# A gated cross-attention and LUT-FFN kernel: GpSimd's first leaves, its adding DMAs and ScalarE's order from unit 8 are moved

**Trace summary.** The page is one execution under the profiler, slowest core; times in us unless marked ns, Lnnn a source line. Parts: engine busy times, 40 slices in busy tenths (PEclk is TensorE's granted clock), DMA queues, the critical chain, the costliest instruction groups (busy, mean ns, idle before and its releaser), DMA issues.

```text
span 231.3 us, 3233 instructions; the slowest of 8 cores (227.9 to 231.3 us)
## 1 busy us (share of the span) xinstructions
PE 195.2 (84%) x1122; PEld 111.4 (48%) x1122; DVE 197.4 (85%) x303; ACT 143.9 (62%) x152; POOL 168.9 (73%) x157
## 2 busy tenths in 40 slices
PE   0003979999998897999979899986999999999994
PEld 0002555453544353465968588442545454555441
DVE  4898899996697896899899999988879999999901
ACT  8428696998798839699554557742593635453230
POOL 8593099983999999389699998673939597886000
PEclk9999999999999999999999999997999999999999
DMA  5999989899999980000001000001010001102011
GB/s 84 307 331 316 342 255 287 212 245 282 323 303 334 310 222 4 1 3 0 3 0 48 0 0 3 0 5 41 3 48 0 0 3 45 44 1 92 3 45 45
DMA packets 14660, 26.56 MB, mean 115 GB/s; under 512 B 2864, under 2 KB 3888, under 8 KB 14128
## 3 DMA queue, kind: packets, MB, share of 16 engines
q1 hardware_dynamic: 13488, 24.19, 33.6%
q0 software_dynamic: 1152, 2.10, 4.9%
HBM read 22.09 MB, written 2.10 MB: 105 GB/s over the span
## 4 chain that ended last, share of the span: by engine, by line
PE 38%; DVE 17%; DMA 16%; ACT 10%; POOL 9%; issue 6%; SPq 1%; ACTq 0%; DVEq 0%; POOLq 0%
DMA area<-ctx 13%; PE acc L1078 9%; PE acc L1080 8%; PE acc L1079 8%; POOL leaf L363 8%; DVE leaf L782 7%; PE acc L1043 5%; DVE st L817 4%; DMA xs<-x 4%; ACT area L495 4%; PE tp L967 3%; PE tp L974 2%; ACT unread L519 2%; ACT leaf L453 2%; POOL q_area L399 2%
## 5 line engine op out<-in xcount | busy, mean ns | idle before, releaser
L363 POOL TENSOR_SCALAR leaf<-b,lutd,lut 128x1024 f32<-128x1024 uint8 x113 | 136.8, 1431 | 26.6 <-DVE leaf L782 23.5
L782 DVE COPY_PREDICATED leaf<-mk,leaf 128x1024 f32<-128x1024 uint8 (+2 forms) x120 | 143.4, 1239 | 11.3 <-POOL leaf L363 4.8
L1043 PE MATMUL acc<-area,q_area 128*128 128x512 f16 x256 | 62.0, 387 | 1.5 <-ACT area L495 1.4
L1043 PEld LDWEIGHTS acc<-area,q_area 128*128 128x128 f16 x256 | 25.0, 99 | 31.0 <-ACT area L495 3.2
L495 ACT ACTIVATE area<-area,par,der 128x2048 uint8<-128x2048 f32 x16 | 33.4, 2094 | 7.4 <-DMA area<-ctx 7.4
L1078 PE MATMUL acc<-area 128*128 128x512 f16 x64 | 24.3, 379 | 0.0
L1080 PE MATMUL acc<-area 128*128 128x512 f16 x64 | 24.3, 379 | 0.0
L1079 PE MATMUL acc<-area 128*128 128x512 f16 x64 | 24.2, 379 | 0.0
L524 ACT ACTIVATE area<-tp 128x1024 f16<-128x1024 f32 (+2 forms) x10 | 8.5, 852 | 21.1 <-PE tp L967 21.1
L453 ACT ACTIVATE leaf<-b,lut,lutd 128x1024 f32<-128x1024 uint8 x15 | 17.8, 1237 | 4.1 <-DVE b L748 2.8
L938 PE MATMUL acc<-ident,area 128*128 128x128 f16 x32 | 3.1, 266 | 18.8 <-ACT area L466 18.8
(11 more groups left out here) (124 smaller groups left out, 270.0 us busy)
## 6 DMA issues: line engine op xcount, KB each, us to landing
area<-ctx SPq DMA_DIRECT2D x16, 1024.0 KB, 12.9
xs<-x SPq DMA_DIRECT2D x4, 1024.0 KB, 13.3
xs<-wT_lower POOLq DMA_DIRECT2D x8, 256.0 KB, 9.2
out<-q_area SPq DMA_DIRECT2D x8, 256.0 KB, 2.0
qw<-planes SPq DMA_DIRECT2D x4, 256.0 KB, 8.6
lut<-lut SPq DMA_DIRECT2D x1, 64.0 KB, 4.0
par<-par SPq DMA_DIRECT2D x1, 3.0 KB, 2.9
bia<-bias SPq DMA_DIRECT2D x1, 4.0 KB, 15.1
```

The lines of the kernel that those rows point to most:

```text
L363: G.tensor_scalar(leaf[:, i] if i else first_leaf(n), b0_bytes(n), lutd[:, n // 2, i:i + 1], lut[:, n // 2, 2 * i:2 * i + 1], ALU.mult, AL ...
L782: V.copy_predicated(L[dst][:, part], mk_bytes[:, bit - 1, part], L[src][:, part]).then_inc(selected, 1)
L1043: last = T.matmul(bank(c, t), q1T[:, t, k], q2[:, c % 2, k], start=k == 0, stop=k == KT - 1)
```

**Timings so far.**

| | before |
|---|---|
| median of 3 runs | 232.97 us (232.93 to 236.58) |
| profiled execution, time / span of its slowest core | 233.12 us / 231.3 us |
| spans of the 8 cores | 227.9 to 231.3 us |
| PE busy | 195.2 us (84%) |
| DVE busy | 197.4 us (85%) |
| POOL busy | 168.9 us (73%) |
| ACT busy | 143.9 us (62%) |
| HBM read, written | 22.09 MB, 2.10 MB |

**Task.**

```python
def _L0_xattn_ref(x1, x2, ...):            # x1 = layernorm(x), x2 = ctx
    q1 = fake_quant(x1, x1_scale, x1_zp)   # round to 0..255, minus the zero point, times the scale
    q2 = fake_quant(x2, x2_scale, x2_zp)
    return jnp.matmul(q1, q2)

def _L0_ffn_ref(x, qweight, lut4, lut8, bias):
    e = jnp.linalg.norm(x, axis=-1) * 1.0 + 0.0
    mask = e > 64.0
    w_l = dequant_kbit(qweight, lut4, 4)   # each weight: 4 bit planes give an index into a row's 16 values
    w_h = dequant_kbit(qweight, lut8, 8)
    y = jnp.where(mask[..., None], x @ w_h.T, x @ w_l.T) + bias
    return y

x = x + jnp.tanh(g_xattn[0]) * _L0_xattn_ref(_layernorm(x), ctx, ...)     # x (2,1024,2048), ctx (2,2048,2048)
x = x + jnp.tanh(g_ffn[0]) * _L0_ffn_ref(_layernorm(x), ...)
```

**Modification.** POOL makes the first leaf of units 1, 2 and 3 right after unit 0's leaves and before its share of quantizing x (`scale`). The adding DMAs are issued after later leaves of a unit, and the memory in which POOL's DMA descriptors are written grows from 1024 to 8192. DVE makes four more selection steps before its first additions and one fewer at two later places. ACT quantizes piece 3 of ctx chunk 0 before `r_high`, takes the root of the second pair before `w_high(4)`, and from unit 8 on has a written-out order in place of `unit_step`, in which the leaves of unit 10 and `w_high(8)` come before `x1_copy(4)`. POOL adds x1 to output tiles 2 and 3 one unit earlier, and to tile 4 before unit 15.

```diff
-ROWS_AFTER = {(6, 1): (0, 1), (6, 2): (2, 3), (7, 2): (4, 5, 6, 7)}
+ROWS_AFTER = {(6, 1): (0, 1), (6, 2): (2, 3), (7, 1): (4, 5, 6, 7)}
-LAND_AFTER = {(2, 3): ((0, 0), (0, 1)), (2, 5): ((0, 2), (0, 3)), (3, 2): ((1, 0), (1, 1)), (4, 4): ((1, 2), (1, 3))}
-OUT_ADD_BEFORE = {11: 0, 12: 1, 14: 2, 15: 3}
+LAND_AFTER = {(2, 5): ((0, 0), (0, 1)), (2, 6): ((0, 2), (0, 3)), (3, 4): ((1, 0), (1, 1)), (4, 6): ((1, 2), (1, 3))}
+OUT_ADD_BEFORE = {11: 0, 12: 1, 13: 2, 14: 3, 15: 4}
...
-X1_OUT_AFTER = {8: (6, 7)}
-EARLY = 12
-Y_AFTER = {6: 0, 7: 1, 9: 2, 10: 3, 12: 4, 13: 5}
+OUTS_BY_POOL = 6
...
+FIRST_LEAVES_AHEAD = (1, 2, 3)
...
 def pool_leaves(n):
-    return [i for i, _ in LEAF_ORDER if i not in act_leaves(n)]
+    return [i for i, _ in LEAF_ORDER if i not in act_leaves(n) and not (i == 0 and n in FIRST_LEAVES_AHEAD)]
...
# POOL
                     leaf_made(n, i)
-                    if (n, a) == (1, 0):
-                        scale(NT - 1)
...
             leaves(0)
             zero_points()
+            for n in FIRST_LEAVES_AHEAD:
+                leaf_made(n, 0)
+            scale(NT - 1)
             for n in range(1, UNITS):
                 if n in OUT_ADD_BEFORE:
                     out_add(OUT_ADD_BEFORE[n])
                 leaves(n)
...
# ACT
-                for i in act_leaves(n)[::-1]:
+                for i in act_leaves(n):
...
             ctx_scale(0, 2)
+            ctx_scale(0, 3)
             r_high()
-            ctx_scale(0, 3)
             r_low()
...
             x1_square(3, 1)
+            root(5, slice(2, 4))
             w_high(4)
-            root(5, slice(2, 4))
             w_low(4)
...
             w_high(7)
             y_scale(1)
             w_low(7)
+            leaves(10)
+            w_high(8)
             x1_copy(4)
             x1_copy(5)
-            for n in range(2 * PAIRED, LAST - 1):
-                unit_step(n)
+            w_low(8)
+            leaves(11)
+            y_scale(2)
+            x1_copy(6)
+            x1_copy(7)
+            w_high(9)
+            w_low(9)
+            leaves(12)
+            y_scale(3)
+            w_high(10)
+            w_low(10)
+            leaves(13)
+            w_high(11)
+            w_low(11)
+            y_scale(4)
+            leaves(14)
+            w_high(12)
+            w_low(12)
+            y_scale(5)
+            leaves(15)
+            w_high(13)
+            w_low(13)
             w_high(LAST - 1)
...
# DVE
-            some(14)
+            some(18)
             x1_chunk(2, PAIRS[0])
             some(9)
             x1_chunk(3, PAIRS[0])
             mean_n(PAIRS[0])
             some(1)
             normal_n(4, PAIRS[0], lambda: some(1))
             x1_chunk(2, PAIRS[1])
-            some(5)
+            some(4)
             x1_add(3, 2)
             some(2)
             x1_add(3, 3)
             mean_n(PAIRS[1])
-            some(2)
+            some(1)
             normal_n(5, PAIRS[1], lambda: None)
...
-    nc = bacc.Bacc("TRN2", target_bir_lowering=False, num_devices=CORES, dynamic_dma_scratch_size=1024)
+    nc = bacc.Bacc("TRN2", target_bir_lowering=False, num_devices=CORES, dynamic_dma_scratch_size=8192)
```

More of the change, by code:

```diff
@@ L94, in pool_leaves @@
 def pool_leaves(n):
-    return [i for i, _ in LEAF_ORDER if i not in act_leaves(n)]
+    return [i for i, _ in LEAF_ORDER if i not in act_leaves(n) and not (i == 0 and n in FIRST_LEAVES_AHEAD)]
 def act_made(n, i):
-    return sum(len(act_leaves(m)) for m in range(n)) + act_leaves(n)[::-1].index(i) + 1
+    return sum(len(act_leaves(m)) for m in range(n)) + act_leaves(n).index(i) + 1
+POOL_ORDER = ([(0, i) for i in pool_leaves(0)] + [(n, 0) for n in FIRST_LEAVES_AHEAD] +
+              [(n, i) for n in range(1, UNITS) for i in pool_leaves(n)])
 def pool_made(n, i):
-    return sum(len(pool_leaves(m)) for m in range(n)) + pool_leaves(n).index(i) + 1
+    return POOL_ORDER.index((n, i)) + 1
 class Count:
@@ L331, in _ @@
             for o in range(OT):
-                if o < len(Y_AFTER):
+                if o < OUTS_BY_POOL:
                     sp.wait_ge(y_ready, o + 1)
                 else:
-                    sp.wait_ge(y_last, o - len(Y_AFTER) + 1)
+                    sp.wait_ge(y_last, o - OUTS_BY_POOL + 1)
                 sp.dma_start(out[o * P:(o + 1) * P, :], o_st[:, o % 2]).then_inc(out_done[o % 2], 16)
@@ L430, in _ @@
                 leaves(n)
-            for o in range(len(OUT_ADD_BEFORE), len(Y_AFTER)):
+            for o in range(len(OUT_ADD_BEFORE), OUTS_BY_POOL):
                 out_add(o)
@@ L528, in w_low @@
                 A.activation(w_blocks(n, v, 1), w_banks(v), ACT.Copy).then_inc(w_out, (v.stop - v.start) // 2)
[L530 to L542, removed]
             def y_scale(o):
@@ L916, in _ @@
                 pass
-            for o in range(len(Y_AFTER), OT):
+            for o in range(OUTS_BY_POOL, OT):
                 dve.wait_ge(f_done, o + 1)
```

**After the run.** The edit saved 3.3% of the run time.

The changed kernel takes 225.30 us (median; the kernel before beside it 232.93 us). The ratio is 0.9674 with a 95% interval of 0.9635 to 0.9713: 7.6 us less, faster. (Single executions in which the cores of one die ran at a lower clock, of 252 to 257 us, are left out of all ratios.)

The account below looks back on a forecast made before the run. The prediction took PE to set the end from about 88 us on, once the last ctx piece is in. Gains of 4.4 (unit 8) + 1.2 (second norm) + 0.6 (ctx piece 3) = 6.2 us gave 226.8 us, range 223.8 to 229.8.

Parts of the forecast that it names:

- PE's wait of 2.89 us: At unit 8 in the FFN: PE's wait for ACT's high half goes whole, 2.89 us of the 4.4 us.
- The lower clock behind the wait: Over the 20 us at unit 8's wait: granted clock 0.91, about 1.8 us of full speed, most of it regained.
- DVE must come forward: Later in the FFN: DVE, busy 19.66 of 20 us, keeps up; steps moved ahead give it over 2 us more.
- POOL's and DVE's idle time in the ctx stage: Ctx stage: POOL's 3.54 us and DVE's 3.90 us go, off the path, paying for DVE's four extra steps.
- The second norm's rows 1.2 us sooner: Second norm: two DVE steps taken out bring its rows forward, for which POOL waited 1.05 us; 1.2 us gained.
- ctx piece 3 quantized sooner: Ctx stage: quantizing ctx piece 3 sooner gains 0.6 us.
- The strongest way to the other side: Ctx stage: adding DMAs crowd the stream, last piece some 10 us later, 238 us; slower by over 2% had chance 0.04.

**Why the prediction was right, and which terms were mis-sized.**

The main cause of the 7.6 us is ACT's order at unit 8, where the FFN is bound by PE. Before, ACT copied x1 for tiles 4 and 5 first, for which it sat idle 4.11 us, then made two leaves in 2.37 us, and only then took the high half that PE waited for. With that one exchange alone in the kernel before, the stretch from the high half of unit 7 to that of unit 9 takes 17.8 us on every core in place of 20.85 to 22.5 us, and the kernel 229.2 us in place of 233.0 (3.6 us less, with 1.0 to 6.2 us in the interval).

- **PE's wait of 2.89 us goes whole.** Right. With everything from unit 8 on alone changed, the kernel took 227.8 us; that stretch was 3.4 us shorter on cores whose clock had not fallen. The term was 0.5 us short: PE's smaller waits at its subtractions (3.6 us in all, not 2.9) went too, 0.36 us of them by the rest of the order.
- **The lower clock behind the wait, 1.8 us, goes too.** Right for the core that set the time, and sized well: where the clock fell the stretch took 1.6 us more. But it had fallen on four of eight cores only. The prediction read it from the slowest core, which is among them because of that. Together with the point above, 5.1 us on that core, against 4.4 us predicted.
- **DVE must come forward and does.** Right in outcome; the help of the steps moved ahead was not needed for it. With everything from unit 8 on alone changed, PE waited for no selection, and DVE's own wait of 2.6 us for ACT's leaves was gone, as the prediction said.
- **POOL's and DVE's idle time in the ctx stage is off the path.** Right for the descriptor memory: with it at 1024 again POOL lost 3.40 us and the kernel took 224.9 us against 225.3. The Trainium skill, page "DMA: Bandwidth & Descriptors", section "Terms", has POOL's descriptors written to rings in SBUF; the run agrees that their room holds POOL back, by those 3.40 us, and no run shows where they lie. That DVE's 3.90 us were off the path was not tried by itself; in the changed kernel DVE waits 2.43 us for PE soon after, in the same stage.
- **The second norm's rows 1.2 us sooner, for POOL's wait of 1.05 us.** Nearly right in size, 1.36 us on all cores (1.55 on one), but read from the wrong wait: POOL's wait for DVE grew to 2.25 us. What went was PE's wait of 1.29 us for these rows. It comes from DVE's order: with the two steps put back (and the root and the adding DMAs, which the timelines rule out here), DVE waited 1.47 us for a leaf and the stretch from the last ctx piece to the rows grew by 2.8 to 3.5 us. The change also has POOL make these rows one leaf earlier; that can't be the cause, as a leaf takes POOL 1.2 us and it now waits 2.25 us for DVE.
- **ctx piece 3 quantized sooner, 0.6 us.** The most mis-sized term: the last piece came 1.4 us sooner on the mean of the cores. The prediction took its 0.6 us from no row. Between 40 and 50 us the cores moved 220 to 258 GB/s before and 272 to 313 after. With ACT quantizing that piece late again in the changed kernel the last one came 2.3 us later, equally on the cores whose clock had stayed at 1.00 in that stage and on the others. So this exchange bears the whole gain. Without it the last piece came 0.9 us later than before the change; how much of that is the other changes of the stage and how much the second chip, no run shows.
- **The strongest way to the other side, adding DMAs that crowd the stream, 238 us.** It fell: the stream ended sooner. With those DMAs put back behind their old leaves the last piece came 0.6 us later on the mean, which no run separates from the spread of the cores and the second chip.

So 6.2 us were forecast and 7.6 us measured; the two sizes that were short are the ctx piece (0.6 for 1.4) and unit 8 (4.4 for 5.1 on the slowest core). Everything from unit 8 on alone gave 5.2 us and everything ahead of it alone 2.8 us, which add up to about the whole. What stays open: what the other edits of the ctx stage give or cost alone, and POOL's leaves made ahead, which were not tried by themselves.

**What to carry to other kernels.**

Where an engine with a fixed order feeds the one that sets the end, look for work in that order which waits for something the bound engine does late, ahead of work which the bound engine waits for: exchanging two such items gave 3.0 to 4.7 us here, while 3.5 us of idle time taken off an engine beside the path gave nothing. Read the stretch on all cores: stretches that agree to 0.03 us sort a change's parts better than times with intervals of 2 us. And steps that fill an engine's idle time are free only at the place where they were put: two selections more around the second norm cost 2.8 us and more once the engine had run ahead of its supply of leaves.

**What the runs showed of the hardware.**

The granted clock after a wait of PE is a matter of chance between cores. The same wait of 2.9 us, at the same work, left the clock at 1.00 on some cores and took it to the lower of its two levels (1.2 of 2.4 GHz) for part of the next 5 us on others, four of eight in the kernel before and five of eight with everything from unit 8 on put back; matmuls then started every 0.43 us in place of 0.22, and the stretch took 1.4 to 1.7 us longer. On core 3 of the kernel before, behind its wait:

```profile
158.93 0.63 PE L1079 MATMUL acc<-area,wT_lower 128*128 128x512 f16 x1
159.35 0.63 PE L1080 MATMUL acc<-area,wT_lower 128*128 128x512 f16 x1
...
161.95 0.38 PE L1078 MATMUL acc<-area,wT_lower 128*128 128x512 f16 x1
162.17 0.38 PE L1079 MATMUL acc<-area,wT_lower 128*128 128x512 f16 x1
```

Which cores it hits changes between executions: core 4 of that second kernel had a mean clock of 0.992 in one and 1.000 in the next. Since the slowest core sets the time, a drop on half of the cores mostly costs the whole drop: in seven executions of the kernel before the slowest core was each time one at 0.990 to 0.993. The Trainium skill, page "TensorE: Matmul & The Clock Gate", Part 1, says that the window over which the clock gate looks is free-running and isn't reset when a kernel starts; that the same wait drops the clock on some cores and not on others agrees with that.
